# Layer 2 of a four-layer graph network: dense halves reordered across groups on one core, and clearing blocks without GpSimd's drain

## The chip, the core and the metric

The kernel runs on 1 core of a Trainium2 chip. The time is that of the device for one execution, in microseconds (us); a reader compares medians of several executions. The engines are TensorE (PE; PEld is its weight load), VectorE (DVE), ScalarE (ACT), GpSimd (POOL) and SyncE (SP), which issues most transfers. The engines run side by side, each takes its own instructions strictly in order, and they wait for each other through semaphores.

## The reference

`x` holds 50000 nodes of 128 features and there are 25000 edges (`src`, `dst`, sorted by `dst`). Four graph layers follow each other, each as `x = x + layer(relu(layernorm(x)))`. What matters here is layer 2, and the dense part of layer 3:

```python
# layer 2
h = jnp.maximum(_layernorm(x), 0.0)
out = segment_sum((h @ W.T)[src], dst)
x = x + out
# layer 3
h = jnp.maximum(_layernorm(x), 0.0)
neigh = segment_sum(h[src], dst) / jnp.maximum(deg, 1.0)[:, None]
rst = (1.0 + eps) * h + neigh
r = jnp.maximum(rst @ W1 + b1, 0.0)      # 128 -> 256
x = x + jnp.maximum(r @ W2 + b2, 0.0)    # 256 -> 128
```

At most 25000 nodes are the `dst` of an edge. For all others layer 2 adds nothing and `neigh` is 0, so layer 3 of such a node needs its own row alone.

## The kernel before

The program is a row of blocks: preparation, layer 0 (`edge_rows`, `softmax`, `scatter_by_source`), layer 1 (`layer1_edges`, `layer1_nodes`), `layer2`, `layer3`. Inside a block each engine has its own list of work, written out by hand in its own order; all five meet in a barrier at a block's end. Between layer 0 and layer 1, and between layer 1 and layer 2, stands one more small block, made by `semaphores` (line 196), in which each engine clears a fifth of the semaphores used so far (L199). This block and the first ones are plain `nc.Block()`; the blocks from `scatter_by_source` on (lines 621, 738, 1062, 1335, 1598) are `nc.Block(no_gpsimd_drain=True)`. In a plain one GpSimd executes a DRAIN before the barrier.

`layer2` does two things at once, in 49 groups (`EG`), looped six groups to a pass (`R = 6`):

- **512 edges of a group.** GpSimd gathers the rows of `src` and `dst` (8 indirect DMAs of 128 rows, `gather`, L1382) four groups ahead into `m_xg`. VectorE forms the layer norm's statistics (`statistics`), ScalarE normalizes (`relu`, L1473), TensorE transposes (`turn`, L1545), VectorE sums along the edges of one `dst` (`scan`, L1431), TensorE multiplies the sums by W (`sums_times_w`, L1552), and VectorE adds the rows of `dst` (`add_rows`, L1424).
- **1024 nodes of a group, in two halves of 512.** This is layer 3 for nodes as if they had no edge, written straight to the output. SP loads `m_nx`; VectorE's `statistics` covers these rows too; then for each half n: `node_relu` (ScalarE, L1481, four instructions, into `m_nh`), `turn_nodes` (TensorE, L1526, into bank 3), `node_evacuate` (ScalarE, L1488, `m_nt`), `hidden` (TensorE, L1285 and L1286, into banks 4 and 5), `hidden_relu` (ScalarE, L1493 and L1494, `m_ut` and `m_vt`), `outer` (TensorE, bias L1018, then L1290 and L1292, into bank 6 or 7), `result` (ScalarE, L1499, `m_z`), `add_nodes` (VectorE, L1419, `m_z` plus `m_nx`), and SP stores `m_z` (`store`, L1352).

Both halves share bank 3 and banks 4 and 5, so each step of one half needs that the step after it has been done for the other. `layer3` later overwrites the rows of the nodes that have edges.

The order on the engines is the one of the `group` functions. On ScalarE, before:

```python
node_evacuate(j, 0); hidden_relu(j, 0); node_evacuate(j, 1)
node_relu(j + 1, b1, 0); result(j, b, i, 0)
hidden_relu(j, 1); node_relu(j + 1, b1, 1); relu(j + 1, b1)
result(j, b, i, 1)
```

(`b1` stands for `(b + 1) % R`.) VectorE's `statistics` is a chain of dependent small instructions. The list `between` holds work that it puts in behind the first of its steps, before it waits for that step. The functions are printed below. GpSimd's `gather(j + 4)` waits until VectorE has written `m_from_i` (`set_from`, L1399), which VectorE does as the first thing of its group j.

Of the kernel before, what the change touches and what calls it, by code (L numbers as in the profile page):

```python
# [18 lines left out]
EG = ET // K  # L19
# [104 lines left out]
def there(g, n):  # L124

    return not isinstance(g, int) or 0 <= g < n
# [53 lines left out]
@contextmanager  # L180
def semaphores(nc, whole, last=False):

    with ExitStack() as ctx:
        known, kept = {}, {}

        def sem(name, pool=False):
            mine = kept if pool else known
            if name not in mine:  # L190
                mine[name] = (whole if pool else ctx).enter_context(nc.semaphore(name))
            return mine[name]
        yield sem
        if last:
            return
        with nc.Block() as block:
            def clear(eng, part):
                for s in list(known.values())[part::5]:
                    eng.sem_clear(s)  # L199

            @block.sync
            def _(sp):
                clear(sp, 0)

            @block.gpsimd
            def _(pool):
                clear(pool, 1)

            @block.vector
            def _(dve):  # L210
                clear(dve, 2)

            @block.scalar
            def _(act):
                clear(act, 3)

            @block.tensor
            def _(pe):
                clear(pe, 4)
# [1077 lines left out]
def layer2(nc, a, sem, sb, bank, ident, x2, xe, out, src_t, where_t, gates):  # L1297
# [3 lines left out]
    with ExitStack() as ctx:  # L1301
        t_ = lambda name, shape, dt=F32: sb("m_" + name, shape, dt, ctx)
        R, S, B = 6, 3, 4
        two, three = range(2), range(S)
# [30 lines left out]
        with nc.Block(no_gpsimd_drain=True) as block:  # L1335
# [60 lines left out]
            @block.vector  # L1396
            def _(dve):
                def set_from(j, b):
                    dve.tensor_copy(from_i[b][:, :], pairs[:, ds(j * 2 * K, 2 * K)]).then_inc(from_set, 1)  # L1399

                def statistics(j, b, i, between):
                    s = ln[b % 2]
                    step = Steps(dve, step_s, j * STATS, passed, between)
                    wait(dve, relued, j - 1)
                    wait(dve, nrelued, 2 * (j - 1))
                    dve.wait_ge(nodes_in[b], 16 * (i + 1))
                    for k in range(0, 2 * K, 2):
                        moments(dve, s, K + k, nx[b][:, k:k + 2, 0:D])
                    dve.wait_ge(gathered[b], 128 * (i + 1))
                    dve.tensor_copy(marks[:, ds(j * K, K)].rearrange("p (k o) -> p k o", o=1), xg[b][:, 0:K, D:D + 1])  # L1410
                    for k in range(0, K, 2):
                        last = moments(dve, s, k, xg[b][:, k:k + 2, 0:D])
                    step(roots(dve, step, s, last, 0, 3 * K))
                    minus_mean_over_root(dve, s, 0, 3 * K).then_inc(stats, 1)
                    step.rest()

                def add_nodes(j, b, n):
                    dve.wait_ge(nres, 2 * j + n + 1)
                    dve.tensor_tensor(half(z[b % S], n), half(z[b % S], n), half(nx[b], n), ALU.add).then_inc(nsums, 1)  # L1419

                def add_rows(j, b, i):
                    wait(dve, kept[b % S], 16 * (2 * i + b // S))
                    dve.wait_ge(back, j + 1)
                    dve.tensor_tensor(res[b % S][:, :, 0:D], bank[2][0:P, 0:K * D].rearrange("p (k d) -> p k d", k=K), half(xg[b], 1), ALU.add).then_inc(results, 1)  # L1424

                def scan(j, b):
                    dve.wait_ge(turned, j + 1)
                    wait(dve, back, j - 1)
                    wait(dve, scanned, j)
                    before = run[(b - 1) % 2][:, GC - 1:GC] if there(j - 1, EG) else 0.0  # L1430
                    dve.tensor_tensor_scan(run[b % 2][:, :], gates[:, ds(j * GC, GC)], bank[b % 2][:, 0:GC], before,  # L1431
                                           ALU.mult, ALU.add).then_inc(scanned, 1)

                def group(j, b, i):
                    b_, i_ = (b - 1) % R, (i if b else i - 1)
                    if there(j + B, EG):
                        set_from(j + B, (b + B) % R)
                    between = []
                    if there(j - 1, EG):
                        between += [lambda n=n: add_nodes(j - 1, b_, n) for n in two]  # L1440
                    if there(j + 2, EG):
                        statistics(j + 2, (b + 2) % R, i + (b + 2) // R, between)
                    else:
                        for emit in between:
                            emit()
                    if there(j - 1, EG):
                        add_rows(j - 1, b_, i_)
                    scan(j, b)

                dve.wait_ge(w_in, 32)  # L1450
                for b in range(B):
                    set_from(b, b)
                n3.make(dve, True)
                dve.tensor_copy(src_f[:, :], src_t[:, :])
                statistics(0, 0, 0, [])
                statistics(1, 1, 0, [])
                dve.wait_ge(cleared, S)
                over(dve, EG, R, B, group)
                last = EG - 1
                step = Steps(dve, step_s, EG * STATS, passed)  # L1460
                step(dve.scalar_tensor_tensor(none[:, :], marks[:, :], 0.0, src_f[:, :], ALU.is_equal, ALU.mult))
                dve.tensor_tensor(where_t[:, :], none[:, :], marks[:, :], ALU.add)
                for n in two:
                    add_nodes(last, last % R, n)
                add_rows(last, last % R, last // R)

            @block.scalar
            def _(act):
# [7 lines left out]
                def node_relu(j, b, n):  # L1476
                    s = ln[b % 2]
                    act.wait_ge(stats, j + 1)
                    wait(act, nturned, 2 * (j - 2) + n + 1)
                    for k in range(n * K, (n + 1) * K):  # L1480
                        ins = act.activation(nh[b % 2][:, k, :], nx[b][:, k, 0:D], ACT.Relu, bias=s.nmr[:, K + k:K + k + 1],  # L1481
                                             scale=s.rstd[:, K + k:K + k + 1])
                    ins.then_inc(nrelued, 1)

                def node_evacuate(j, n):
                    act.wait_ge(nturned, 2 * j + n + 1)
                    wait(act, nmm, 2 * (j - 1) + n + 1)
                    act.activation(nt[n][:, :], bank[3][:, 0:GC], ACT.Copy).then_inc(nevac, 1)  # L1488

                def hidden_relu(j, n):  # L1490
                    act.wait_ge(nmm, 2 * j + n + 1)
                    wait(act, nout, 2 * (j - 1) + n + 1)
                    act.activation(ut[n][:, :], bank[4][:, 0:GC], ACT.Relu, bias=n3.b1[:, 0:1])  # L1493
                    act.activation(vt[n][:, :], bank[5][:, 0:GC], ACT.Relu, bias=n3.b1[:, 1:2]).then_inc(nrelu2, 1)  # L1494
# [4 lines left out]
                    act.activation(flat(half(z[b % S], n)), bank[6 + n][0:P, 0:K * D], ACT.Relu).then_inc(nres, 1)  # L1499

                def group(j, b, i):
                    node_evacuate(j, 0)
                    hidden_relu(j, 0)
                    node_evacuate(j, 1)
                    if there(j + 1, EG):
                        node_relu(j + 1, (b + 1) % R, 0)
                    result(j, b, i, 0)
                    hidden_relu(j, 1)
                    if there(j + 1, EG):
                        node_relu(j + 1, (b + 1) % R, 1)  # L1510
                        relu(j + 1, (b + 1) % R)
                    result(j, b, i, 1)

                act.wait_ge(n3.consts, n3.N_CONSTS)
                for n in two:
                    node_relu(0, 0, n)
                relu(0, 0)
                over(act, EG, R, 1, group)

            @block.tensor  # L1520
            def _(pe):
# [31 lines left out]
                    last.then_inc(back, 1)  # L1553

                def group(j, b, i):
                    turn_nodes(j, b, 0)
                    turn(j, b)
                    hidden(j, 0)
                    turn_nodes(j, b, 1)
                    outer(j, 0)  # L1560
                    hidden(j, 1)
                    if there(j - 1, EG):
                        sums_times_w(j - 1, (b - 1) % R)
                    outer(j, 1)

                pe.wait_ge(w_in, 32)
                pe.wait_ge(n3.made, 1)
                over(pe, EG, R, 1, group)
                sums_times_w(EG - 1, (EG - 1) % R)


# [251 lines left out]
```

## Time and profile before

| what | value |
|---|---|
| median of 3 runs | 3243.91 us (3243.39 to 3249.77) |
| the profiled execution's own time | 3245.99 us |
| its span | 3244.3 us |
| mean granted TensorE clock | 0.841 of full |
| layer 2, from the barrier of its start to that of its end | 2080.2 to 2727.6 us |
| layer 3, to the end | 2727.6 to 3244.2 us |

The profile is of one execution. "Busy" is the time in which an engine executes something; the time in brackets behind an instruction is that in which its engine stood idle before it, and the arrow names what ended it. GpSimd's indirect DMA is listed with the time in which GpSimd prepares it, and the transfer itself lands later.

### The profile page before, as it was taken

What the parts mean: (1) busy time and instruction counts of PE and PEld (TensorE: products, weight loads), DVE (VectorE), ACT (ScalarE), POOL (GpSimd) and SP (SyncE); (2) the same over time, 40 slices, a digit from 0 to 9 for tenths busy, and PEclk for the clock granted to TensorE, in tenths of its full rate; (3) what the DMA queues carried; (4) which work ended last, traced back from release to release, by engine and by line L of the source; (5) the groups of instructions that cost most, each with busy time, mean ns of one, the idle gap of its engine ahead of it and who ended that gap; (6) DMA issues with size and microseconds to landing.
All of it is one profiled execution on the core that took longest, in us unless ns stands there. A gap on an engine that the chain in (4) does not pass through costs nothing. (4 is left out here: it accounts for less than half of the span.)

```text
span 3244.3 us, 46491 instructions
## 1 busy us (share of the span) xinstructions
PE 2098.2 (65%) x10847; PEld 1568.3 (48%) x10847; DVE 1830.2 (56%) x6991; ACT 1731.7 (53%) x3688; POOL 1903.5 (59%) x1834
## 2 busy tenths in 40 slices
PE   4666673555551444444499999388888885666666
PEld 3444442555551233222387888356565654434443
DVE  3444445544441666556488889655555554655554
ACT  3444442000000777666498889467777774544444
POOL 6777771667676777777400000276666652777776
PEclk9999999877775555556599999699999998888888
DMA  5555551344444788878544454345445442222221
GB/s 183 188 185 184 184 184 49 59 57 58 55 59 104 254 271 254 257 245 258 180 154 172 168 177 166 109 136 151 152 149 152 149 143 90 64 67 70 73 75 54
DMA packets 221905, 465.35 MB, mean 143 GB/s; under 512 B 43753, under 2 KB 99734, under 8 KB 221808
## 3 DMA queue, kind: packets, MB, share of 16 engines
q1 hardware_dynamic: 143408, 354.88, 32.2%
q0 software_dynamic: 78400, 109.47, 16.0%
q14 instruction: 72, 0.59, 0.1%
q8 instruction: 25, 0.41, 0.1%
HBM read 276.14 MB, written 195.89 MB: 145 GB/s over the span
## 5 line engine op out<-in xcount | busy, mean ns | idle before, releaser
L1382 POOL DMA_INDIRECT m_xg<-table,m_from_i x392 | 386.2, 985 | 237.7 <-DVE m_from_i L1399 127.1
L337 POOL DMA_INDIRECT a_xg<-in_x,a_cur x392 | 370.7, 946 | 126.9 <-issue 106.1
L644 POOL DMA_INDIRECT agg<-b_tot,b_idx x196 | 316.1, 1613 | 187.2 <-DMA agg<-b_tot,b_idx 69.3
L694 PE MATMUL bank<-b_msg,b_same 128*128 128x128 f32 x1568 | 240.4, 329 | 200.5 <-DVEq L666 200.5
L694 PEld LDWEIGHTS bank<-b_msg,b_same 128*128 128x128 f32 x1568 | 235.3, 243 | 205.5 <-DVEq L666 116.8
L401 ACT ACTIVATE a_hs<-a_xg,a_ln_nmr,a_ln_y 128x128 f32<-128x128 f32 x392 | 156.0, 480 | 252.0 <-DVE a_ln_nmr L101 252.0
L1101 POOL COPY d_z<-d_ag 128x8 f32<-128x8 f32 x49 | 9.9, 201 | 439.9 <-DMA table<-d_z 420.0
L1623 POOL DMA_INDIRECT n_xg<-table,n_from_i x196 | 187.7, 958 | 120.8 <-DVE n_from_i L1654 62.3
L969 PE MATMUL bank<-ident,e_h 128*128 128x128 f32 x196 | 54.6, 434 | 313.0 <-ACT e_h L918 313.0
L808 POOL DMA_INDIRECT agg<-e_res,e_to_i x196 | 216.1, 1102 | 69.7 <-issue 55.5
L798 POOL DMA_INDIRECT e_ga<-agg,e_from_i x196 | 214.4, 1094 | 60.2 <-issue 57.8
L683 ACT ACTIVATE b_tot<-bank 128x512 f32<-128x512 f32 x28 | 16.7, 597 | 433.0 <-DMA agg<-b_tot,b_idx 265.6
L1633 POOL DMA_INDIRECT out_x<-n_res,n_to_i x196 | 198.2, 1011 | 66.4 <-issue 57.7
L79 DVE BATCH_NORM_STATS2 a_ln_st<-a_xg 128x6 f32<-128x256 f32 x196 | 69.5, 416 | 263.8 <-DMA a_xg<-in_x,a_cur 263.8
L969 PEld LDWEIGHTS bank<-ident,e_h 128*128 128x128 f32 x196 | 35.0, 217 | 328.8 <-ACT e_h L918 261.8
L1285 PE MATMUL bank<-n_rt,n_w 128*128 128x512 f32 x98 | 80.1, 911 | 160.1 <-DVE n_rt L1687 159.8
L1481 ACT ACTIVATE m_nh<-m_nx,m_ln_nmr,m_ln_y 128x128 f32<-128x128 f32 x392 | 160.6, 489 | 42.2 <-DVE m_ln_nmr L101 42.2
L1169 ACT ACTIVATE d_h<-d_x,d_ln_nmr,d_ln_y 128x128 f32<-128x128 f32 x368 | 151.5, 489 | 24.2 <-DVE d_ln_nmr L101 23.9
L1493 ACT ACTIVATE m_ut<-bank,m_b 128x512 f32<-128x512 f32 x98 | 67.3, 687 | 155.9 <-PE bank L1286 155.9
L1188 ACT ACTIVATE d_yn<-bank,d_ln_nmr,d_ln_y 128x128 f32<-128x128 f32 x392 | 145.6, 455 | 5.3 <-DVE d_ln_nmr L101 5.3
L662 DVE SCALAR_TENSOR_TENSOR b_same<-b_keyrow,b_key,earlier 128x128 f32<-128x128 int32 (+6 forms) x196 | 145.6, 743 | 0.0
L1290 PE MATMUL bank<-m_w,m_ut 128*128 128x128 f32 x784 | 114.3, 289 | 47.1 <-ACT m_vt L1494 47.1
(300 smaller groups left out, 6261.9 us busy)
## 6 DMA issues: line engine op xcount, KB each, us to landing
agg<-a_zeros SPq DMA_DIRECT2D x49, 528.0 KB
d_ag<-agg SPq DMA_DIRECT2D x49, 528.0 KB, 5.4
table<-d_z SPq DMA_DIRECT2D x49, 528.0 KB, 3.0
m_nx<-table SPq DMA_DIRECT2D x49, 528.0 KB, 3.7
agg<-a_zeros SPq DMA_DIRECT2D x49, 512.0 KB
e_na<-agg SPq DMA_DIRECT2D x49, 512.0 KB, 7.5
x<-e_na SPq DMA_DIRECT2D x49, 512.0 KB, 6.7
d_x<-x SPq DMA_DIRECT2D x49, 512.0 KB, 4.5
```

The lines of the kernel that those rows point to most:

```text
L337: pool.indirect_dma_start(out=xg[b][:, k, :], out_offset=None, in_=a["x"][:, :], in_offset=bass.IndirectOffsetOnAxis(ap=cur[b][:, k:k + 1] ...
L401: act.activation(hs[c][:, k, :], xg[b][:, k, :], ACT.Relu, bias=ln[c].nmr[:, k:k + 1], scale=ln[c].rstd[:, k:k + 1]).then_inc(relued, 1)
L644: pool.indirect_dma_start(out=agg0[:, :], out_offset=bass.IndirectOffsetOnAxis(ap=idx[b][:, k:k + 1], axis=0), in_=tot[b][:, k, :], in_off ...
L662: last = dve.scalar_tensor_tensor(same[b][k][:, :, :].rearrange("p o q -> p (o q)"), keyrow[b][:, 0:(k + 1) * P], key[:, ds(t, 1)], earlie ...
L694: last = pe.matmul(bank[2 * b + o // K][0:P, o % K * D:(o % K + 1) * D], same[b][k][:, o, :], msg[b][:, k, :], start=(k == o), stop=(k == ...
L798: pool.indirect_dma_start(out=ga[b][:, k, :], out_offset=None, in_=agg0[0:N, :], in_offset=bass.IndirectOffsetOnAxis(ap=from_i[b][:, k:k + ...
L808: pool.indirect_dma_start(out=agg1[:, :], out_offset=bass.IndirectOffsetOnAxis(ap=to_i[b][:, k:k + 1], axis=0), in_=res[b % S][:, k, :], i ...
L1169: last = act.activation(h[n][:, k, :], x[b][:, m, :], ACT.Relu, bias=s.nmr[:, m:m + 1], scale=s.rstd[:, m:m + 1])
L1382: pool.indirect_dma_start(out=xg[b][:, k, :], out_offset=None, in_=x2[0:N, :], in_offset=bass.IndirectOffsetOnAxis(ap=from_i[b][:, k:k + 1 ...
L1481: ins = act.activation(nh[b % 2][:, k, :], nx[b][:, k, 0:D], ACT.Relu, bias=s.nmr[:, K + k:K + k + 1], scale=s.rstd[:, K + k:K + k + 1])
L1623: pool.indirect_dma_start(out=xg[b][:, k, :], out_offset=None, in_=table[:, :], in_offset=bass.IndirectOffsetOnAxis(ap=from_i[b][:, k:k + ...
L1633: pool.indirect_dma_start(out=out[:, :], out_offset=bass.IndirectOffsetOnAxis(ap=to_i[b % S][:, k:k + 1], axis=0), in_=res[b % S][:, k, :] ...
```

## The change

Three things change. First, the block that clears semaphores gets `no_gpsimd_drain=True`; it is built twice. Second, in layer 2 the dense chain of a half is spread over two groups: on TensorE the outer product of half 1 of group j - 1 now stands in group j, the outer product of half 0 at the end of its own group, and `turn_nodes` of half 0 of group j + 1 is issued in group j; ScalarE's `result` of group j - 1 is in group j, and `node_evacuate` of half 0 of group j + 1 in group j. Third, VectorE's second `add_nodes` leaves the list between the steps of `statistics` and stands behind `scan`. What no longer fits inside the loop stands before and behind it.

```diff
@@ semaphores @@
-        with nc.Block() as block:
+        with nc.Block(no_gpsimd_drain=True) as block:
@@ layer2, vector, group @@
                     between = []
                     if there(j - 1, EG):
-                        between += [lambda n=n: add_nodes(j - 1, b_, n) for n in two]
+                        between += [lambda: add_nodes(j - 1, b_, 0)]
...
                     if there(j - 1, EG):
                         add_rows(j - 1, b_, i_)
                     scan(j, b)
+                    if there(j - 1, EG):
+                        add_nodes(j - 1, b_, 1)
@@ layer2, scalar @@
                 def group(j, b, i):
-                    node_evacuate(j, 0)
-                    hidden_relu(j, 0)
-                    node_evacuate(j, 1)
+                    for n in two:
+                        if there(j - 1, EG):
+                            result(j - 1, (b - 1) % R, i if b else i - 1, n)
+                        if there(j + 1, EG):
+                            node_relu(j + 1, (b + 1) % R, n)
+                        hidden_relu(j, n)
+                        if n == 0:
+                            node_evacuate(j, 1)
+                        elif there(j + 1, EG):
+                            node_evacuate(j + 1, 0)
                     if there(j + 1, EG):
-                        node_relu(j + 1, (b + 1) % R, 0)
-                    result(j, b, i, 0)
-                    hidden_relu(j, 1)
-                    if there(j + 1, EG):
-                        node_relu(j + 1, (b + 1) % R, 1)
                         relu(j + 1, (b + 1) % R)
-                    result(j, b, i, 1)
 
                 act.wait_ge(n3.consts, n3.N_CONSTS)
                 for n in two:
                     node_relu(0, 0, n)
+                node_evacuate(0, 0)
                 relu(0, 0)
                 over(act, EG, R, 1, group)
+                for n in two:
+                    result(EG - 1, (EG - 1) % R, (EG - 1) // R, n)
@@ layer2, tensor @@
                 def group(j, b, i):
-                    turn_nodes(j, b, 0)
-                    turn(j, b)
                     hidden(j, 0)
                     turn_nodes(j, b, 1)
-                    outer(j, 0)
+                    turn(j, b)
+                    if there(j - 1, EG):
+                        outer(j - 1, 1)
                     hidden(j, 1)
+                    if there(j + 1, EG):
+                        turn_nodes(j + 1, (b + 1) % R, 0)
                     if there(j - 1, EG):
                         sums_times_w(j - 1, (b - 1) % R)
-                    outer(j, 1)
+                    outer(j, 0)
 
                 pe.wait_ge(w_in, 32)
                 pe.wait_ge(n3.made, 1)
+                turn_nodes(0, 0, 0)
                 over(pe, EG, R, 1, group)
+                outer(EG - 1, 1)
                 sums_times_w(EG - 1, (EG - 1) % R)
```

TensorE's queue in a group of the loop, before (the digits are those of the buffers and banks: `m_nt0` is half 0, bank 4 and 5 the hidden layer, bank 6 and 7 the outer products of half 0 and 1):

```order
L1526 MATMUL bank3<-ident,m_nh1 128x128 x4
L1545 MATMUL bank1<-ident,m_h1 128x128 x4
L1285 MATMUL bank4<-m_nt0,m_w1 128x512
L1286 MATMUL bank5<-m_nt0,m_w1 128x512
L1526 MATMUL bank3<-ident,m_nh1 128x128 x4
L1018 MATMUL bank6<-m_b2s,m_ones 128x512
L1290 MATMUL bank6<-m_w2,m_ut0 128x128 x4
L1292 MATMUL bank6<-m_w2,m_vt0 128x128 x4
L1285 MATMUL bank4<-m_nt1,m_w1 128x512
L1286 MATMUL bank5<-m_nt1,m_w1 128x512
L1552 MATMUL bank2<-m_w,m_run0 128x128 x4
L1018 MATMUL bank7<-m_b2s,m_ones 128x512
```

Between the hidden product of half 0 (L1285 and L1286 with `m_nt0`) and its outer product (`m_ut0`) stand four transposes and the bias. The same engine and group in the change:

```order
L1285 MATMUL bank4<-m_nt0,m_w1 128x512
L1286 MATMUL bank5<-m_nt0,m_w1 128x512
L1532 MATMUL bank3<-ident,m_nh1 128x128 x4
L1551 MATMUL bank1<-ident,m_h1 128x128 x4
L1018 MATMUL bank7<-m_b2s,m_ones 128x512
L1290 MATMUL bank7<-m_w2,m_ut1 128x128 x4
L1292 MATMUL bank7<-m_w2,m_vt1 128x128 x4
L1285 MATMUL bank4<-m_nt1,m_w1 128x512
L1286 MATMUL bank5<-m_nt1,m_w1 128x512
L1532 MATMUL bank3<-ident,m_nh0 128x128 x4
L1558 MATMUL bank2<-m_w,m_run0 128x128 x4
L1018 MATMUL bank6<-m_b2s,m_ones 128x512
```

The outer product of half 1 (bank 7) is here that of the group before, and the one of half 0 (bank 6) has moved behind everything else of the group.

ScalarE's queue in a group of the change (`m_nt` is `node_evacuate`, `m_nh` is `node_relu`, `m_h` is `relu`, `m_z` is `result`):

```order
L1501 ACTIVATE m_z0<-bank6 128x512
L1480 REGISTER_ALU
L1483 ACTIVATE m_nh1<-m_nx5,m_ln1_nmr,m_ln1_y 128x128 x4
L1495 ACTIVATE m_ut0<-bank4,m_b1 128x512
L1496 ACTIVATE m_vt0<-bank5,m_b1 128x512
L1488 REGISTER_ALU
L1490 ACTIVATE m_nt1<-bank3 128x512
L1501 ACTIVATE m_z0<-bank7 128x512
L1483 ACTIVATE m_nh1<-m_nx5,m_ln1_nmr,m_ln1_y 128x128 x4
L1495 ACTIVATE m_ut1<-bank4,m_b1 128x512
L1496 ACTIVATE m_vt1<-bank5,m_b1 128x512
```

The two `m_z` are now results of the group before, and `m_nt1` is written behind `m_ut0` and `m_vt0`.

## Rows read from the trace of the kernel before

**Rows 1.** The page: busy time, share of the span and instructions of each engine.

```profile
PE 2098.2 (65%) x10847; PEld 1568.3 (48%) x10847; DVE 1830.2 (56%) x6991; ACT 1731.7 (53%) x3688; POOL 1903.5 (59%) x1834
```

**Rows 2.** Tile m_z, ScalarE: duration min/median/max in ns, first and last start in us.

```profile
L1499 ACT ACTIVATE m_z<-bank x98: 575/597/597, 2111.9 to 2721.9; 128x512 f32<-128x512 f32 x98
```

**Rows 3.** Timeline of TensorE, 2262 to 2276 us: start, duration, what.

```profile
2261.54 1.13 PE L1285 MATMUL bank<-m_nt,m_w 128*128 128x512 f32 x2 [0.23 <-ACT m_nt L1488]
...
2263.36 0.60 PE L1526 MATMUL bank<-ident,m_nh 128*128 128x128 f32 x4
2263.80 0.38 PE L1018 MATMUL bank<-m_b2s,m_ones 65*128 65x512 bf16 x1
2264.88 1.16 PE L1290 MATMUL bank<-m_w,m_ut 128*128 128x128 f32 x8 [0.70 <-ACT m_vt L1494]
...
2266.77 1.02 PE L1285 MATMUL bank<-m_nt,m_w 128*128 128x512 f32 x2
...
2268.49 1.05 PE L1552 MATMUL bank<-m_w,m_run 128*128 128x128 f32 x8
2269.38 0.38 PE L1018 MATMUL bank<-m_b2s,m_ones 65*128 65x512 bf16 x1
2270.01 1.16 PE L1290 MATMUL bank<-m_w,m_ut 128*128 128x128 f32 x8 [0.25 <-ACT m_vt L1494]
...
2271.90 0.60 PE L1526 MATMUL bank<-ident,m_nh 128*128 128x128 f32 x4
...
2274.04 1.12 PE L1285 MATMUL bank<-m_nt,m_w 128*128 128x512 f32 x2 [0.30 <-ACT m_nt L1488]
```

**Rows 4.** Waits, 2300 to 2700 us (32 groups): us in total, times, longest us.

```profile
ACT m_ut L1493 <- PE bank L1286: 101.4, 64, 2.1
...
POOL m_xg L1382 <- DVE m_from_i L1399: 66.5, 29, 2.5
PEld bank L1290 <- ACT m_vt L1494: 55.3, 64, 1.1
...
PEld bank L1545 <- ACT m_h L1473: 22.0, 27, 0.8
...
PEld bank L1285 <- ACT m_nt L1488: 16.9, 32, 0.5
```

**Rows 5.** Timeline of ScalarE, 2262 to 2276 us.

```profile
2263.57 0.69 ACT L1493 ACTIVATE m_ut<-bank,m_b 128x512 f32<-128x512 f32 x1 [2.08 <-PE bank L1286]
```

**Rows 6.** Busy time by stretch: us, busy of five engines, PEclk, DMA share, GB/s.

```profile
2300.00:2350.00 50.00, 42.68 (x250) 29.82 (x249) 27.55 (x93) 36.64 (x80) 31.71 (x33) 1.00 0.49 150
```

**Rows 7.** Line L337, layer 0's gathers on GpSimd.

```profile
L337 POOL DMA_INDIRECT a_xg<-in_x,a_cur x392: 940/944/1114, 14.8 to 503.8; - x196
```

**Rows 8.** Timelines of VectorE and GpSimd in layer 2, three places.

```profile
2163.25 0.96 POOL L1382 DMA_INDIRECT m_xg<-table,m_from_i  x1 [0.30 <-issue]
2163.45 0.68 DVE L1419 TENSOR_TENSOR m_z<-m_z,m_nx 128x512 f32<-128x512 f32 x1
...
2263.57 0.68 DVE L1419 TENSOR_TENSOR m_z<-m_z,m_nx 128x512 f32<-128x512 f32 x1
...
2263.66 1.43 POOL L1382 DMA_INDIRECT m_xg<-table,m_from_i  x1 [0.30 <-issue]
...
2362.31 0.94 POOL L1382 DMA_INDIRECT m_xg<-table,m_from_i  x1 [1.51 <-issue]
```

**Rows 9.** Lines L196 (clearing block) and L1062 (layer 1's last block), sequencers of the engines.

```profile
L196 ACTq DRAIN  x2: 14/14/14, 1028.4 to 2071.8; - x2
L196 POOLq DRAIN  x2: 4112/6170/8227, 1028.4 to 2071.8; - x2
...
L196 PEldq DRAIN  x2: 13/13/13, 1028.9 to 2072.7; - x2
L196 SPq EVENT_SEMAPHORE  x2: 17/17/17, 1032.7 to 2080.2; - x2
...
L1062 POOLq EVENT_SEMAPHORE  x2: 17/17/17, 2070.6 to 2070.7; - x2
```

## Prediction

> **What bounds the kernel now.** I read the page first, then the waits of the stage that the diff touches, then its timeline engine by engine. The page shows no engine near full: TensorE is busy for 65% of the span and GpSimd for 59% [rows 1]. So shares of the whole span decide nothing, and the stage has to be read by itself. Layer 2 runs from the first to the last m_z evacuation in 610.0 us for 49 groups [rows 2]. In its steady part the first hidden product of a group begins at 2261.54 and the next one at 2274.04: **12.50 us for a group** [rows 3].
>
> In 2300 to 2700 us, 32 groups, I ask who waits for whom. ScalarE waits 101.4 us for the hidden product before m_ut, 3.17 us a group. TensorE's weight loads wait on ScalarE for m_vt, m_h and m_nt: 55.3 + 22.0 + 16.9 = 94.2 us, 2.94 us a group [rows 4]. Each waits for the other in turn, so neither engine is the bound: the **round trip** between them is. The timeline shows it: the hidden product of half 0 starts at 2261.54, ScalarE's m_ut can start only at 2263.57, and the outer product of the same half stands next on TensorE, so it starts at 2264.88, 1.3 us later, after waiting for m_ut and m_vt [rows 3, 5].
>
> What each engine would need without those waits, for a group of 12.50 us:
> - TensorE: 12.50 - 2.94 = 9.56. Added up from starts instead: two hidden products at 1.72 (2266.77 to 2268.49), the sums 0.89 (to 2269.38), three transposes at 0.44, two biases at up to 0.38, two outer products at 1.89 (2270.01 to 2271.90) make 10.2 [rows 3]. The second counts a weight load in front of each outer product that is exposed only because it waited. So 9.6 to 10.2.
> - ScalarE: 12.50 - 3.17 = 9.3 [rows 4].
> - VectorE: 27.55 of 50 us, 6.9 [rows 6].
> - GpSimd: 8 gathers a group. Layer 0, where gathers come without a break, has 392 of them from 14.8 to 503.8 us, 489.0 / 391 = 1.25 us each [rows 7]: **10.0 us**. It now waits 66.5 us / 32 = 2.1 us a group for VectorE's m_from_i [rows 4].
>
> **The change, part by part.**
>
> *The new order.* No product, activation or gather is added or removed; they move. On TensorE the outer product of half 0 now stands behind turn_nodes 1, turn, the outer product of the group before, hidden 1, turn_nodes 0 and the sums. From starts: 0.44 + 0.44 + 2.1 + 1.72 + 0.44 + 0.89 = 6.0 us lie between the end of hidden 0 and it, against the 0.44 of before, while ScalarE needs 1.3 for m_ut and m_vt. The same holds for half 1: hidden 1, then 0.44 + 0.89 + 2.1 + 1.72 + 0.88 = 6.0 before its outer product. The transposes get theirs too: turn_nodes 0 of the next group is issued 3 us ahead of its hidden product. The tightest pair is turn_nodes 1, node_evacuate 1, hidden 1: 0.44 + 2.1 = 2.5 us of other work lies between, and ScalarE needs about 0.6 for m_nt, but m_ut and m_vt stand in front of it in its queue (1.3). I count up to 0.3 us of wait there; with TensorE's 9.6 that is still under 10.0. So the round trip goes, and what is late next is **GpSimd**, at 10.0.
>
> *GpSimd against VectorE.* In this stage one gather of a group takes longer. The one at 2263.66 took 1.43 us instead of 0.94. It started while VectorE's m_z add (2263.57, 0.68 long, both inputs in SBUF) ran, and it ended 0.84 after that add did. The gather at 2163.25 started before the add at 2163.45 and took 0.96 [rows 8]. So an add delays a gather only if the gather starts inside it, a chance of 0.68 / 1.25 = 0.54, by 0 to 0.5. Today this is free, since GpSimd waits for m_from_i anyway. Once GpSimd is the bound it counts: two adds, now apart, at a mean of 0.54 x 0.3 = 0.17 each give 0.35 a group. Bounds: 0 (both miss) and 0.9 (both hit fully). The Trainium skill says the same of the cause (SBUF — State Buffer, Who interferes with whom): a VectorE instruction with two SBUF inputs contends with a GpSimd instruction that reads SBUF. Its text infers that descriptor generation is spared, which would make this term 0; the trace speaks for the term, with 1.43 against 0.94.
>
> *A pause on GpSimd.* In front of the gather of 2362.31 GpSimd stood idle for 1.51 us where 0.30 is usual, and nothing that the profile shows held it [rows 8]. It recurs each 125 us, 80 gathers, four times in this stage. Today it hides in the wait; then it counts: 4 x 1.2 = 5 us. Bounds: 0 and 5.
>
> *Group time.* 10.0 + 0.35 = 10.35 us against 12.50: 2.15 x 48 = **-103 us**. Bounds: 10.0 gives -120, 10.9 gives -77.
>
> *Filling and emptying.* What now overlaps across groups must be begun and ended outside the loop: the last outer product, the sums and the last m_z come after the loop, 1.9 + 0.9 + 1.3, and GpSimd gains nothing in the first group. **+5** (2 to 8).
>
> *add_nodes 1 moved behind the scan, VectorE.* Same instruction, same 0.68. Behind it stand the next m_from_i and statistics, which GpSimd and ScalarE need one to four groups later; SP's store of m_z, the keeping of m_res and the next load of m_nx wait for it, and that load has more than two groups (over 20 us) in hand. 0.
>
> *Prologue copies* (turn_nodes, node_evacuate, two results): counted in filling.
>
> *The drain.* Two clearing blocks lose GpSimd's DRAIN: 4112 and 8227 ns, 12.3 us, where ScalarE's DRAIN there takes 14 ns. They start at 1028.4 and 2071.8; the last of the others, TensorE's, starts at 1028.9 and 2072.7, and SP is let go only at 1032.7 and 2080.2, with everybody else [rows 9]. Without them each block can end 0.2 us after TensorE's: 3.6 + 7.3 = **-11 us**. Bounds: 0, if what it waited for turns up in the next GpSimd instruction, and -11. I take -11, as the blocks that already go without a drain hand over at once (at layer 1's end GpSimd's two barrier steps stand at 2070.6 and 2070.7) [rows 9]. Against it stands a rule. The Trainium skill (VectorE: DVE Perf Modes, The DRAIN you can't avoid) has the boilerplate DRAIN at a constant 12 ns or so on all five engines; by that this part would be worth nothing. ScalarE's row agrees with it, GpSimd's is hundreds of times longer and disagrees.
>
> **Sum.** -103 + 5 + 5 - 11 = -104 us. The profiled execution took 3245.99 us (span 3244.3), 2.1 above the median of the runs: 3246 - 104 = 3142, less 2 gives **3140 us** for the median.
>
> **The rivals.** (Times are those of the median.) A measurement of this kernel can tell 0.2%, 6.5 us, from no change.
> 1. *The hand-offs do not clear.* ScalarE's queue is strict, and m_nt 1 stands behind m_ut and m_vt; if 1 us of wait stays in the loop on top of TensorE's 10.2, a group takes 11.3: 1.2 x 48 = -57, + 5, - 11 = -63, **3181 us**. For it: TensorE's upper figure is already above GpSimd's. Against: 6.0 us lie in front of each outer product. Chance 0.10.
> 2. *The drain's wait comes back* in the next GpSimd instruction: **3151 us**. For it: its length of 4112 and 8227 ns looks like a poll, not like work; against: the blocks without it. Chance 0.08.
> 3. *VectorE and ScalarE take turns*, which makes it slower than before. VectorE's statistics now hold an add that waits for ScalarE's first result of the same group, and ScalarE's node_relu waits for statistics. If those were of the same group, a group would take 6.9 + 9.3 = 16.2 us: 3.7 x 48 = +178 - 11, **3411 us**. It decides once VectorE is more than a group (10 us) late, since node_relu of group j+1 uses statistics made in VectorE's group j-1. GpSimd being the bound makes VectorE late by exactly the lead of the gathers, which is what speaks for it; that lead is four groups at issue and two at use, which speaks against. Chance 0.03.
> 4. *No effect*: the stage is held by something that the order doesn't touch, the transfers say. They are at 0.49 of their time in this stage [rows 6] and would be at 0.6. With rival 2 on top that is no gain at all, **3244 us**. Chance 0.02.
>
> **How the numbers follow.** My forecast, GpSimd as the bound at 10.0 to 10.9 us a group, has 0.77. Its ends: -120 + 2 - 11 = -129, 3115; and, with the pauses and a part of the drains, -77 + 8 + 5 - 8 = -72, 3172. Rival 2 lies inside this range of 3115 to 3172 and rival 1 outside. The two cases that it covers hold 0.85; a little of each may fall beyond the ends, which leaves 0.8. Faster by over 0.2%: cases 0.77 + 0.10 + 0.08 = 0.95; within 0.2%: 0.02; slower: 0.03.
>
> **What would show it.** In layer 2: gathers at 1.25 us without a wait for m_from_i; the wait of m_ut for the hidden product under 0.5 us a group; a new wait of VectorE for the gathers in its statistics; 10.0 to 10.9 us between groups; long gathers once or twice a group or never. At the clearing blocks, no GpSimd DRAIN and 4 and 7 us less standstill. TensorE still waiting over 1 us a group for ScalarE, with GpSimd waiting for m_from_i, would make rival 1 right.

## The result, and the profile after

| what | before | after |
|---|---|---|
| median | 3246.4 us (3243.39 to 3249.77, 4 runs) | 3123.68 us (3119.68 to 3127.55, 4 runs) |
| the profiled execution's own time | 3245.99 us | 3127.55 us |
| its span | 3244.3 us | 3125.7 us |
| layer 2, barrier to barrier | 2080.2 to 2727.6: 647.4 us | 2069.1 to 2608.3: 539.2 us |
| layer 3, to the end | 516.7 us | 517.4 us |

The ratio is 0.9622, with a 95% interval of 0.9605 to 0.9639. Between the two profiled executions lie 118.4 us where the sum had 104: layer 2 gives 108.2, the two clearing blocks 10.7, and nothing else moves by more than 1 us.

Layer 2 first. The first and last m_z evacuation, which answer to [rows 2]:

```profile
L1501 ACT ACTIVATE m_z<-bank x98: 577/597/597, 2107.6 to 2602.6; 128x512 f32<-128x512 f32 x98
```

495.0 us instead of 610.0. TensorE's queue in the same kernel, 2301 to 2316 us (start, duration, what), which answers to [rows 3]:

```profile
2305.33 1.02 PE L1285 MATMUL bank<-m_nt,m_w 128*128 128x512 f32 x2
2306.19 1.02 PE L1286 MATMUL bank<-m_nt,m_w 128*128 128x512 f32 x2
2307.05 0.60 PE L1532 MATMUL bank<-ident,m_nh 128*128 128x128 f32 x4
2307.49 0.60 PE L1551 MATMUL bank<-ident,m_h 128*128 128x128 f32 x4
2307.92 0.38 PE L1018 MATMUL bank<-m_b2s,m_ones 65*128 65x512 bf16 x1
2308.14 1.05 PE L1290 MATMUL bank<-m_w,m_ut 128*128 128x128 f32 x8
2309.03 1.06 PE L1292 MATMUL bank<-m_w,m_vt 128*128 128x128 f32 x8
2309.93 1.02 PE L1285 MATMUL bank<-m_nt,m_w 128*128 128x512 f32 x2
...
2314.98 1.02 PE L1285 MATMUL bank<-m_nt,m_w 128*128 128x512 f32 x2
```

No row has a bracket: in this group nothing waits. From hidden product to hidden product of the same half it is 2314.98 - 2305.33 = 9.65 us, and the bias costs 0.22 (2307.92 to 2308.14), the outer product 1.79. That is TensorE's own length of a group.

The waits of 2200 to 2500 us, some 29 groups (us in total, times, longest), which answer to [rows 4]:

```profile
DVE m_marks L1410 <- DMA m_xg<-table,m_from_i: 84.2, 27, 6.5
POOL m_xg L1382 <- issue: 64.0, 210, 0.3
...
ACT m_nh L1483 <- DVE m_ln_nmr L101: 17.2, 13, 2.4
ACT m_z L1501 <- PE bank L1292: 13.8, 22, 0.8
PEld bank L1285 <- ACT m_nt L1490: 13.1, 12, 2.1
...
POOL m_xg L1382 <- DVE m_from_i L1399: 6.1, 20, 0.3
```

ScalarE's wait of 3.17 us a group for the hidden product is not there any more, and TensorE's wait for m_vt has gone too. The longest wait is a new one: VectorE waits for the gathers to land. What is left of TensorE's own waits is 13.1 us for m_nt, 0.45 a group. GpSimd itself waits for nobody: the rows of m_from_i have at most 0.3 us, the time that also lies between two gathers, where before it waited 2.1 us a group. Its own row (duration min/median/max in ns, first and last start), to be read beside [rows 7]:

```profile
L1382 POOL DMA_INDIRECT m_xg<-table,m_from_i x392: 940/944/1460, 2073.0 to 2574.9; - x196
```

391 steps in 501.9 us are 1.284 each, 10.27 us a group. GpSimd was at 2083.9 to 2668.7 before, 584.8 us. So the stage is now three pieces end to end: 3.9 us from the barrier to the first gather, 501.9 of gathers, 33.4 behind the last one to the next barrier. Before they were 3.7, 584.8 and 58.9.

The clearing blocks (L196) have no DRAIN of GpSimd. These rows answer to [rows 9]:

```profile
L196 SPq EVENT_SEMAPHORE  x4: 17/17/17, 1028.3 to 2069.1; - x4
...
L196 PEldq DRAIN  x2: 13/13/13, 1028.8 to 2068.8; - x2
```

From the end of the block in front they last 1027.5 to 1029.0 and 2066.9 to 2069.1 instead of 1027.7 to 1032.7 and 2070.8 to 2080.2: 3.5 and 7.2 us less.

### The profile page after: what moved, and what is told of

It reads as the page before. It is cut to its first block and busy times, and to the rows that moved or that the text cites. A ratio compares the mean times of both kernels' runs of the same rounds, so it can differ in the third digit from the quotient of the medians.

```text
span 3125.7 us, 46525 instructions
## 1 busy us (share of the span) xinstructions
PE 2051.8 (66%) x10847; PEld 1574.4 (50%) x10847; DVE 1831.3 (59%) x6991; ACT 1725.5 (55%) x3688; POOL 1899.9 (61%) x1834
## 5 line engine op out<-in xcount | busy, mean ns | idle before, releaser
L1382 POOL DMA_INDIRECT m_xg<-table,m_from_i x392 | 382.8, 976 | 150.0 <-issue 108.2
L337 POOL DMA_INDIRECT a_xg<-in_x,a_cur x392 | 371.0, 946 | 126.8 <-issue 106.7
L1483 ACT ACTIVATE m_nh<-m_nx,m_ln_nmr,m_ln_y 128x128 f32<-128x128 f32 x392 | 160.8, 485 | 66.7 <-DVE m_ln_nmr L101 66.6
L1285 PE MATMUL bank<-n_rt,n_w 128*128 128x512 f32 x98 | 79.5, 905 | 163.0 <-DVE n_rt L1697 162.9
L1225 PEld LDWEIGHTS bank<-ident,d_ag 128*128 128x128 f32 x784 | 104.9, 195 | 48.6 <-issue 48.6
```

What stands on the lines that cost most here:

```text
L337: pool.indirect_dma_start(out=xg[b][:, k, :], out_offset=None, in_=a["x"][:, :], in_offset=bass.IndirectOffsetOnAxis(ap=cur[b][:, k:k + 1] ...
L1382: pool.indirect_dma_start(out=xg[b][:, k, :], out_offset=None, in_=x2[0:N, :], in_offset=bass.IndirectOffsetOnAxis(ap=from_i[b][:, k:k + 1 ...
```

## The experiments

Runs of the kernel before that were timed beside these kernels had medians of 3243.8 us (13 runs for the first four kernels, 15 for those with 7 or 9 gathers) and 3243.35 us (9 runs for the last two). Each ratio is to the median beside it.

### The drain alone

```diff
--- before.py
-        with nc.Block() as block:
+        with nc.Block(no_gpsimd_drain=True) as block:
```

> The kernel before with one edit: the clearing blocks go without GpSimd's drain. Theory (the drain is dead time for all engines): 11 us less than before, near 3235, ratio 0.9966, with the first clearing block 3.5 us shorter and the second 7.2. Rival (the wait comes back in GpSimd's next instruction, or is swallowed by a later wait): no change, ratio 1.000.

Measured: 3234.42 us, ratio 0.9968 (0.9959 to 0.9978), 9.4 us less. Layer 2 from barrier to barrier took 647.7 us, as before. Layer 1, between the two blocks, took 1040.7 us in this profile against 1038.1 before; in the seven other profiles without the drains it took 1037.0 to 1038.5, so these 2.6 us do not come from the drain. The wait does not come back; rival 2 falls.

### The order alone

```diff
--- after.py
-        with nc.Block(no_gpsimd_drain=True) as block:
+        with nc.Block() as block:
```

> The changed kernel with the drains put back, so that only the order of layer 2 is changed. Theory: the two parts are independent, so 11 us slower than the changed kernel, near 3135, ratio to before 0.966; layer 2 is still 539 us from barrier to barrier. Rival (they interact: the drain's end shifts what layer 2 starts with): off from 3135 by more than 5 us.

Measured: 3137.5 us, ratio 0.9679 (0.9662 to 0.9695); layer 2 took 536.0 us. That is 14 us over the changed kernel's median where 11 were expected; the ratios lie 0.0057 apart, each with an interval of 0.0017 to either side, so 11 and 14 are not told apart. Within the intervals the parts add up: 0.9968 x 0.9679 = 0.9648 against 0.9622. Layer 2 is 3.2 us shorter here than in the changed kernel, with the same instructions in the same order: 37 of its gathers took over 1.0 us, 9.3 us too long in all, against 42 and 12.7 in the changed kernel (the section on relu and addition says why). So much differs from one execution to the next. The drains in this run take what they took before, to the nanosecond, at another point of the time:

```profile
L196 POOLq DRAIN  x2: 4112/6170/8227, 1028.1 to 2070.3; - x2
```

### One gather fewer and one more, in the new order and in the old

These four ask which engine sets the length of a group. With 7 gathers the eighth one's rows, the `dst` rows of each fourth set of 128 edges, are zeros in the sum. The extra gather goes into a tile that nothing reads.

```diff
# 7 gathers; VectorE clears m_xg's last part once, ahead of the loop
-                    dve.wait_ge(gathered[b], 128 * (i + 1))
+                    dve.wait_ge(gathered[b], 112 * (i + 1))
...
-                    for k in range(2 * K):
+                    for k in range(7):
                         pool.indirect_dma_start(
# 9 gathers; the wait is for 144 * (i + 1)
+                    pool.indirect_dma_start(
+                        out=extra[b][:, :], out_offset=None, in_=x2[0:N, :],
+                        in_offset=bass.IndirectOffsetOnAxis(ap=from_i[b][:, 0:1], axis=0)).then_inc(gathered[b], 16)
```

> The changed kernel with 7 gathers a group in layer 2 instead of 8: the eighth (the dst rows of every fourth set of 128 edges) is left out, its rows are zeros. Theory G (GpSimd bounds the group at 8 x 1.25): GpSimd would need 8.75 us, so TensorE's queue takes over at 9.6 to 10.2; 3 to 30 us faster than the changed kernel, GpSimd waits for m_from_i again. Rival T (TensorE's queue is already the bound): no change.

> The changed kernel with one more gather a group in layer 2, into a tile of its own. Theory G: 9 x 1.25 + 0.3 = 11.5 us a group against 10.3: 55 to 65 us slower than the changed kernel, near 3183. Rival T: no change up to 10.3, so 40 us or less.

> The kernel before with 7 gathers a group in layer 2 instead of 8 (the same one left out). The round trip between TensorE and ScalarE bounds the group at 12.5 us: no change, within 4 us of before. If gathers held the kernel before, up to 1.25 x 49 = 61 us faster.

> The kernel before with one more gather a group in layer 2. GpSimd would need 11.25 to 11.9 us of 12.5: no change, within 6 us of before. If gathers held the kernel before: 61 us slower.

| gathers a group | new order | layer 2 | old order | layer 2 |
|---|---|---|---|---|
| 7 | 3102.66 us, 0.9563 (0.9535 to 0.9591) | 515.5 us | 3237.09 us, 0.9981 (0.9969 to 0.9992) | 642.5 us |
| 8 | 3123.68 us | 539.2 us | 3243.8 us | 647.4 us |
| 9 | 3184.31 us, 0.9815 (0.9786 to 0.9843) | 597.8 us | 3249.24 us, 1.0018 (1.0006 to 1.0029) | 652.3 us |

The ninth gather costs 58.6 us of layer 2 in the new order, 49 x 1.25 = 61 less the collisions that fell differently (35 gathers took over 1.0 us, 10.0 us too long in all, where 42 and 12.7 were with eight), and 4.9 in the old one. The old order is bound by the round trip, the new one by GpSimd. Taking one away gives 23.7 us, not 61, since another engine takes over. The waits of the run with 7 gathers in the new order, 2200 to 2500 us, say which:

```profile
DVE m_res L1424 <- PE bank L1560: 75.2, 31, 2.4
...
POOL m_xg L1382 <- DVE m_from_i L1399: 23.6, 31, 1.0
```

GpSimd waits again, VectorE waits for TensorE's sums, and 31 waits in 300 us are 9.68 us a group. In the stretches of 2200 to 2500 us TensorE is busy without a gap:

```profile
2200.00:2300.00 100.00, 100.00 (x641) 78.05 (x641) 72.67 (x241) 92.97 (x210) 71.25 (x74) 1.00 0.58 187
2300.00:2400.00 100.00, 100.00 (x642) 78.08 (x641) 71.31 (x242) 92.26 (x208) 72.27 (x73) 1.00 0.61 191
```

(TensorE is the first busy time.) So TensorE needs 9.65 to 9.7 us a group, 0.6 less than GpSimd with its collisions, and 0.35 less than GpSimd's free 10.0.

In the old order the ninth gather costs 5.4 us and the missing one gives 6.7; for the latter at most 4 had been expected, so that expectation was missed. The traces show where this lies. From the barrier to the first evacuation of m_z it is 31.6, 31.7 and 32.5 us (7, 8 and 9 gathers), to that of the third group 56.7, 61.8 and 66.6, and from there to the last one 580.0, 579.8 and 579.8. Nearly the whole difference of 5 us is in the second and third group; behind them, a group takes the same time with 7, 8 or 9 gathers. That it comes from VectorE waiting there for the first groups of gathers fits this, but was not tried by itself.

### Both additions between the statistics again

```diff
--- after.py
-                        between += [lambda: add_nodes(j - 1, b_, 0)]
+                        between += [lambda n=n: add_nodes(j - 1, b_, n) for n in two]
...
-                    if there(j - 1, EG):
-                        add_nodes(j - 1, b_, 1)
```

> The changed kernel with both m_z additions of VectorE again between the steps of the statistics. Theory (GpSimd bounds the group, everything else has slack): two adjacent adds span 1.4 us, longer than the 1.25 between gathers, so a gather is held in nearly every group, 0.3 to 0.5 us: 10.3 to 10.5 us a group, 0 to 10 us slower than the changed kernel's 3124. Rival (the second add, which waits for ScalarE's second result in the middle of its group, holds the statistics up and with them ScalarE): over 1 us a group, 48 us or more slower.

Measured: 3127.56 us, ratio 0.9642 (0.9626 to 0.9658), layer 2 539.8 us. The rival falls. In the profile 45 gathers take over 1.0 us, 14.4 us too long in all, against 42 with 12.7 in the changed kernel. The third part of the change is thus worth between nothing and 4 us: the intervals overlap, and 1.7 us of collisions is less than what lies between two executions of the same order (12.7 and 9.3 above).

### Relu and addition in one instruction of VectorE, from PSUM

```diff
--- after.py, layer2
                 def add_nodes(j, b, i, n):
-                    dve.wait_ge(nres, 2 * j + n + 1)
-                    dve.tensor_tensor(half(z[b % S], n), half(z[b % S], n), half(nx[b], n), ALU.add).then_inc(nsums, 1)
+                    dve.wait_ge(nout, 2 * j + n + 1)
+                    wait(dve, stored[b % S], 16 * (2 * i + b // S))
+                    dve.scalar_tensor_tensor(half(z[b % S], n), bank[6 + n][0:P, 0:K * D].rearrange("p (k d) -> p k d", k=K), 0.0, half(nx[b], n),
+                                             ALU.max, ALU.add).then_inc(nsums, 1)
# ScalarE: no result(); TensorE's outer waits for nsums in place of nres
```

> The changed kernel with the outer product's relu and the addition of m_nx done by one VectorE instruction that reads PSUM and one SBUF tile, so ScalarE's m_z goes and no VectorE instruction of that size has two SBUF inputs. Theory (GpSimd is the bound, and only adds with two SBUF inputs hold its gathers): long gathers vanish (42 of them, 12.7 us in the profile after), 10.0 us a group, 11 to 13 us faster than the changed kernel, near 3111. Rival T (TensorE's queue is the bound): less than 3 us. Rival (any VectorE instruction of 0.7 us holds gathers): as many long gathers as before, no gain.

Measured: 3112.36 us, ratio 0.9598 (0.9582 to 0.9614), layer 2 527.6 us, 11.6 less. The gathers of this kernel (min/median/max) beside those of the changed one above:

```profile
L1382 POOL DMA_INDIRECT m_xg<-table,m_from_i x392: 940/944/1009, 2070.5 to 2559.7; - x196
```

The longest takes 1009 ns instead of 1460, and the 391 steps take 489.2 us, 1.251 each: the free rate of [rows 7]. An instruction of the same size with one operand in PSUM and one in SBUF holds no gather: 50 gathers start inside one of these, and none takes over 0.96 us.

The edit also puts another kind of instruction in the place of the addition. The changed kernel itself tells the two apart, since its m_res addition is a TENSOR_TENSOR too, of the same shape, but with its first operand in PSUM. Rows of VectorE and GpSimd in the changed kernel (start, duration, what):

```profile
2305.86 0.67 DVE L1419 TENSOR_TENSOR m_z<-m_z,m_nx 128x512 f32<-128x512 f32 x1
2305.91 1.43 POOL L1382 DMA_INDIRECT m_xg<-table,m_from_i  x1 [0.30 <-issue]
...
2316.28 0.68 DVE L1424 TENSOR_TENSOR m_res<-bank,m_xg 128x512 f32<-128x512 f32 x1
2316.72 0.94 POOL L1382 DMA_INDIRECT m_xg<-table,m_from_i  x1 [0.30 <-issue]
```

Over the whole stage 45 gathers start inside an m_z addition and 41 of them take over 1.0 us, ending 0.81 us or more after the addition. 34 start inside an m_res addition and no m_z addition, and none is held. 64 have started before an m_z addition that begins while they run, and none of these is held either. The 42nd long gather is the first of the stage, with 1.01 us.

### The same kernel with idle additions

```diff
--- e4_psum_add
                         add_nodes(j - 1, b_, i_, 1)
+                        wait(dve, idled, 2 * (j - 1))
+                        for n in two:
+                            dve.tensor_tensor(idle[2 + n][:, :, :], idle[0][:, :, :], idle[1][:, :, :], ALU.add).then_inc(idled, 1)
```

> The kernel of e4_psum_add with two needless VectorE additions a group of layer 2, one behind the other, each with two SBUF inputs and of the size of m_z, their result unused. VectorE would be busy 8.5 of 10 us a group, so it does not become the bound. Theory (an addition with two SBUF inputs holds a gather that starts during it): 40 to 55 long gathers again, 12 to 22 us slower than e4_psum_add, near 3129. Rival (what e4_psum_add gained came from ScalarE and its shorter hand-off, not from the gathers): under 4 us.

Measured: 3125.39 us, ratio 0.9632 (0.9618 to 0.9647), 13.0 us more than without them. 43 gathers take over 1.0 us, 13.1 us too long in all, and 40 of these started inside an idle addition. The whole queue is as long as in the changed kernel:

```profile
L1384 POOL DMA_INDIRECT m_xg<-table,m_from_i x392: 940/944/1468, 2070.6 to 2572.7; - x196
```

Nothing reads what these additions write, and besides VectorE no engine has more to do. With the m_res rows above, it is the two SBUF operands of VectorE's addition that hold GpSimd's gather, and the queue's 12.8 us more (502.1 against 489.2) are the kernel's 13.0. The rival, a gain from ScalarE's shorter list, falls: ScalarE has the short list here too.

### The fusion in layer 3 too

```diff
--- e4_psum_add, layer3
                 def add_rows(j, b, i):
-                    dve.wait_ge(raw, j + 1)
-                    dve.tensor_tensor(res[b % S][:, :, :], res[b % S][:, :, :], xd[b][:, :, 0:D], ALU.add).then_inc(results, 1)
+                    dve.wait_ge(mo, j + 1)
+                    wait(dve, written[b % S], 64 * (2 * i + b // S))
+                    dve.scalar_tensor_tensor(res[b % S][:, :, :], bank[6][0:P, 0:K * D].rearrange("p (k d) -> p k d", k=K), 0.0, xd[b][:, :, 0:D],
+                                             ALU.max, ALU.add).then_inc(results, 1)
# ScalarE: no result(); TensorE's outer waits for results in place of raw
```

> The kernel of e4_psum_add with the same fusion in layer 3: one VectorE instruction does relu and the addition of n_xd from PSUM, ScalarE's n_res goes. Layer 3 lasts 517 us for 392 indirect DMAs in 49 groups, and its writes take 1018 ns on average against 945 of a free gather. Theory (GpSimd bounds layer 3 too, and additions with two SBUF inputs hold it): 8 to 14 us faster than e4_psum_add, near 3101, ratio to before 0.956. Rival (VectorE now frees the outer product's bank later than ScalarE did, so TensorE waits): no gain or up to 15 us slower than e4_psum_add.

Measured: 3107.15 us, ratio 0.9577 (0.9564 to 0.959), 5.2 us less than e4_psum_add, where 8 to 14 had been expected, and the fastest kernel here whose result is complete. The slowest of its five runs (3109.12) lies below the fastest of the four of e4_psum_add (3110.22), though the intervals of the two ratios touch. So the sign was right and the size not. Layer 3 takes 511.4 us against 515.4; in the ten other profiles it takes 516.4 to 518.8. Layer 3's writes at their longest fall from 1278 to 1020 ns; the two rows are those of e4_psum_add and of this kernel:

```profile
L1641 POOL DMA_INDIRECT out_x<-n_res,n_to_i x196: 969/973/1278, 2630.1 to 3107.4; - x196
```

```profile
L1641 POOL DMA_INDIRECT out_x<-n_res,n_to_i x196: 969/973/1020, 2632.9 to 3104.8; - x196
```

The error was in the yardstick: I had compared the writes' mean of 1018 ns with the 945 of a gather, but a write that nothing holds takes 973. In e4_psum_add 37 writes take over 1.03 us, all of them started inside the n_res addition, and they are 5.7 us too long in all; here there is none. The mean of the 196 writes goes from 1007 to 986 ns, which is 4.1 us.

## Why the prediction was right, point by point

The forecast was 3140 us in 3115 to 3172; 3123.68 lies inside, 16 us under the forecast. The mechanism was right; three terms of the sum were not.

- **The round trip bounds the kernel before.** Shown. A gather more or less moves it by 5 us at the start and by nothing a group, and the new order takes away ScalarE's wait of 3.17 us a group.
- **GpSimd bounds the kernel after, at 8 x 1.25.** Shown by the ninth gather (58.6 us in the new order, 4.9 in the old) and by the 392 gathers that run without a wait.
- **TensorE at 9.6 to 10.2.** It is 9.65. The lower end, taken by subtracting the waits, was right. Adding up starts counted the weight load that had only been exposed because of the wait, and gave the bias its duration (0.38) instead of its step (0.22). Rival 1 rested on that upper end and on 1 us of wait a group (its 11.3 should read 11.2 by its own terms, 5 us less). The wait for m_nt is there, but it is 0.45 us a group, and 9.65 + 0.45 stays under GpSimd's 10.27.
- **Collisions, 0.35 us a group.** They cost 12.7 us in 49 groups, 0.26. Mechanism and place were right, and the kernels with and without two SBUF operands show it both ways. Of the 98 additions 41 held a gather, 0.42 where the chance was put at 0.54; their mean delay was 0.3, as put. The number is partly luck: 12.7 us here, 9.3 in the same order with the drains.
- **The pause, +5 us.** This term was wrong. Of the 391 steps after, only one is over 2 us, and it holds the three memsets. What the four pauses of before were stays open; they came where GpSimd had just waited for m_from_i, so they were no piece of its queue that had to be paid anyway. The run with 7 gathers in the new order, in which GpSimd waits for m_from_i again, has three of them again (steps of 2.55 us, 84 gathers apart); the ones with 8 or 9 gathers in the new order have none.
- **Filling and emptying, +5 us.** Wrong in sign. 48 x (12.50 - 10.27) = 107, and layer 2 gave 108.2, so it was -1. I had counted what TensorE does outside its loop, but TensorE's ends are not what bounds the stage. With GpSimd as the bound, the stage is its queue plus what lies behind the last gather, and that tail shrank too, from 58.9 to 33.4 us. GpSimd no longer runs four groups ahead: where it waits for m_from_i, four groups of the stage's own length and some 8 us more lie behind the last gather (58.9 with groups of 12.50, 46.1 with the 9.65 of 7 gathers in the new order), and where it is the bound, less (33.4, and 32.7 with 9 gathers).
- **The drain, -11 us.** 10.7 in the profiles, 9.4 in the runs with it alone. The Trainium skill (VectorE: DVE Perf Modes, The DRAIN you can't avoid) has about 12 ns for the boilerplate DRAINs of preamble and postamble, on all five engines. The prediction set this against the term, but the DRAIN here stands at a block's end in the middle of the program, which that figure does not cover: GpSimd's took 4112 and 8227 ns, and nearly all of it was time of the kernel.
- **add_nodes behind the scan, 0.** Within what the comparison can tell (0 to 4 us).
- **Rival 3, VectorE and ScalarE taking turns.** ScalarE waited 17.2 us in 300 for statistics, 0.6 a group, as a consequence of the gathers. Two groups of distance were enough.

The miss of 14 us against the profiled execution is thus the pause (5), filling (6) and the collisions (4). All three had been put too high.

## What to carry to other kernels

When two engines each wait for the other in every group and neither is full, what helped here was to put the other half's work between a product and the one that needs its result; the gain is the difference to the next engine's queue, so compute that queue first, by its free rate in another stage of the same kernel and by subtracting waits rather than adding durations. Once an engine's queue is the bound, small things that were hidden become the price: here VectorE additions with two SBUF operands, which an operand in PSUM avoids. Estimate a stage bound by one queue as start, queue and tail, not as a number of periods.

## What the runs showed of the hardware that was not expected

GpSimd's DRAIN took 4112 and 8227 ns in the same two places whether layer 2 had the old or the new order; the second is twice the first to within 3 ns. What it does in that time stays open. It is not longer where GpSimd has more behind it: in the kernel before the short one began 2.7 us after an indirect DMA of layer 0, the long one 26 us after a small copy and 478 us after GpSimd's last indirect DMA. A long DRAIN does not have to cost anything either. At the end of layer 0's first block (L286) it is recorded from 489.8 to 513.3 us, 8.6 us beyond the last gather, while ScalarE's in the same block began only at 518.4.

The granted clock of layer 0 has to be read with care. Between 100 and 200 us the view gives 1.00 for the changed kernel and 0.50, the level of 1.2 GHz, for e4_psum_add, which is identical there:

```profile
100.00:200.00 100.00, 69.53 (x221) 47.44 (x221) 47.22 (x351) 47.17 (x110) 75.66 (x80) 1.00 0.55 186
```

```profile
100.00:200.00 100.00, 69.86 (x221) 47.74 (x220) 47.33 (x353) 47.17 (x110) 75.62 (x81) 0.50 0.55 186
```

The trace of the changed kernel has no clock record at all before 575 us, that of e4_psum_add has them from 44 us on, and where there is no record the view shows 1.00. The durations tell the level: the transposes of that layer take 422 ns in the one and 421 in the other, four in a row 1.11 and 1.12 us, while four of the same form in layer 2, at 1.00, take 273 ns each and 0.60 in a row. So TensorE ran at the slower level in layer 0 in both, and the mean clock of a profile (0.833 and 0.751) says nothing of these two kernels' times.
